# First layer: each graph's logits product over all 128 rows instead of its own 32

### What is the reference?

```python
feat_proj = (feats @ fc_w + fc_b).reshape(bs, n, HEADS, dim).transpose(0, 2, 1, 3)
q = feat_proj @ q_w + q_b
k = feat_proj @ k_w + k_b
logits = q + jnp.swapaxes(k, -1, -2)
masked = logits + (1.0 - adj_mat[:, None]) * NEG
masked = jax.nn.leaky_relu(masked, negative_slope=0.01)
attn = jax.nn.softmax(masked, axis=-1)
out = attn @ feat_proj
```

### Which lines change?

`lhs` becomes two tensors with a 128-row block for every graph of a group; GpSimd clears them once at the start. VectorE writes the 32 rows of each graph into that graph's own block, in four instructions instead of one. The logits matmul then contracts over all 128 partitions: the rows of the other three graphs meet zeros. The two tensors lie in space that the first layer did not use; the second layer's later weight loads wait for the last logits product as well.

```diff
@@ prepare_attention, gpsimd
         pool.memset(k.ones_rows[:, :], 1.0).then_inc(k.constants_set, 1)
+        for lhs in k.lhs:
+            pool.memset(lhs[:, :, :], 0.0).then_inc(k.lhs_cleared, 1)
@@ prepare_mlps, sync
+        sp.wait_ge(before["spread"], k.graphs)
         sp.wait_ge(before["feat_made"], k.graphs)
@@ attention, logits
-            rows = slice(W * q, W * (q + 1))
             for half in range(2):
                 hs = slice(half * H // 2, (half + 1) * H // 2)
-                mm = pe.matmul(z_ps[:, hs, :], rounded(lhs[rows, j, :]), rounded(keys[rows, j, hs, :]),
+                mm = pe.matmul(z_ps[:, hs, :], rounded(lhs[j][:, q, :]), rounded(keys[:, j, hs, :]),
                                start=True, stop=True)
@@ attention, halves
             wait(dve, spread, QUAD * (g - 1))
-            dve.tensor_scalar(rounded(lhs[:, j, :]), pair, k.is_query[:, 0:1], k.is_key[:, 0:1],
-                              ALU.mult, ALU.add).then_inc(lhs_made, 1)
+            after_last(dve, g, (k.lhs_cleared, 2))
+            for q in range(QUAD):
+                rows = slice(W * q, W * (q + 1))
+                last = dve.tensor_scalar(rounded(lhs[j][rows, q, :]), pair[rows], k.is_query[rows, 0:1],
+                                         k.is_key[rows, 0:1], ALU.mult, ALU.add)
+            last.then_inc(lhs_made, 1)
@@ lay_out
-    k.lhs = k.rounded_at("lhs", at["lhs"].again(), 2, P)
+    k.lhs = (k.rounded_at("lhs_0", at["xin"].again(), QUAD, P), k.rounded_at("lhs_1", at["w1_t"].again(), QUAD, P))
```

More of the change, by code:

```diff
@@ L1529, in lay_out @@
     k.always, k.constants_set, k.folded = k.sem("always"), k.sem("constants_set"), k.sem("folded")
-    k.bias_steps = k.sem("bias_steps")
+    k.bias_steps, k.lhs_cleared = k.sem("bias_steps"), k.sem("lhs_cleared")
     k.strip_made, k.late_set = k.sem("strip_made"), k.sem("late_set")
```

### Where does the old version spend its time?

How to read it: one execution, slowest core, us unless ns; L and a number is a source line. 1 busy time by engine, 2 the same in 40 slices (tenths; PEclk the granted TensorE clock), 3 DMA queues, 4 the chain that set the end, 5 groups by cost and what they waited for, 6 DMA issues and landing times.

```text
span 1501.7 us, 24651 instructions
## 1 busy us (share of the span) xinstructions
PE 1412.0 (94%) x8168; PEld 1086.0 (72%) x8168; DVE 1202.1 (80%) x2873; ACT 996.4 (66%) x1443; POOL 952.0 (63%) x747
## 2 busy tenths in 40 slices
PE   4999999999999999999979999999989888999995
PEld 3788888888888888888866666676656555677774
DVE  3888888888888888888845777777779998777776
ACT  1688888888888888888844444444444445477776
POOL 0778878878878878878755555556534443354544
PEclk8899999999999999999989999999989999999998
DMA  8100000000000000000000000000000000011112
GB/s 246 36 8 15 15 8 15 13 10 15 8 15 15 9 15 15 8 15 23 1 20 0 1 1 1 1 1 2 1 0 1 1 1 1 1 43 43 38 42 64
DMA packets 43583, 28.86 MB, mean 19 GB/s; under 512 B 3137, under 2 KB 39362, under 8 KB 43458
## 3 DMA queue, kind: packets, MB, share of 16 engines
q1 hardware_dynamic: 41442, 27.20, 6.3%
q10 hardware_dynamic: 2016, 0.08, 0.1%
HBM read 18.89 MB, written 8.39 MB: 18 GB/s over the span
## 4 chain that ended last, share of the span: by engine, by line
PE 65%; DVE 20%; issue 6%; POOL 5%; ACT 3%; DMA 1%; ACTq 0%; DVEq 0%; POOLq 0%
PE psum L617 10%; PE psum L929 7%; PE psum L603 5%; PE psum L1315 5%; PE psum L451 4%; PE psum L592 4%; PE psum L453 4%; PE psum L452 4%; PE psum L1316 4%; DVE softmax_words L743 3%; DVE softmax_words L776 3%; DVE x_all L436 2%; POOL norm_words L428 2%; PE psum L1308 2%; PE psum L1300 2%
## 5 line engine op out<-in xcount | busy, mean ns | idle before, releaser
L861 POOL TENSOR_TENSOR work<-work,softmax_words 128x1024 f32<-128x1024 f32 x128 | 242.9, 1898 | 137.9 <-DVE softmax_words L743 137.8
L617 PEld LDWEIGHTS psum<-work 128*128 128x128 f32 x2048 | 249.1, 192 | 12.0 <-ACT work L687 2.7
L617 PE MATMUL psum<-work 128*128 128x128 f32 x2048 | 250.3, 275 | 2.2 <-ACT work L687 2.2
L827 POOL TENSOR_TENSOR work<-work,softmax_words 128x1024 f32<-128x1024 f32 x128 | 243.2, 1900 | 4.3 <-DVE softmax_words L779 4.3
L743 DVE TENSOR_REDUCE softmax_words<-work 128x8 f32<-128x1024 f32 x128 | 155.9, 1218 | 66.3 <-ACT work L702 66.3
L428 POOL TENSOR_TENSOR norm_words<-norm_words,minus_half 128x4 f32<-128x4 f32 x64 | 65.0, 1015 | 196.2 <-DVE norm_words L415 196.2
L672 ACT ACTIVATE work<-psum 128x1024 f32<-128x1024 f32 x128 | 131.2, 1025 | 71.5 <-PE psum L617 71.4
L994 ACT ACTIVATE work<-work,rmsw 128x512 f32<-128x512 f32 x128 | 90.5, 724 | 119.7 <-DVE work L1031 119.5
L803 DVE TENSOR_TENSOR work<-psum,work 128x1024 f32<-128x1024 f32 x128 | 154.9, 1211 | 6.8 <-ACT work L695 4.9
L776 DVE TENSOR_REDUCE softmax_words<-work 128x8 f32<-128x1024 f32 x128 | 154.9, 1210 | 0.0
L656 ACT ACTIVATE work<-work 128x1024 f32<-128x1024 f32 x128 | 135.2, 1056 | 29.2 <-POOL work L861 27.0
(11 more groups left out here) (175 smaller groups left out, 3247.2 us busy)
## 6 DMA issues: line engine op xcount, KB each, us to landing
work<-in_adj SPq DMA_DIRECT2D x32, 256.0 KB, 2.7
out<-x_all SPq DMA_DIRECT2D x32, 256.0 KB, 2.3
work<-in_L_gnn_fc_w SPq DMA_DIRECT2D x1, 512.0 KB, 3.5
work<-in_L_gnn_fp_w SPq DMA_DIRECT2D x1, 512.0 KB, 6.1
x_all<-in_x SPq DMA_DIRECT2D x1, 512.0 KB, 7.4
work<-in_L_gnn_W SPq DMA_DIRECT2D x2, 256.0 KB, 3.1
work<-in_L_gnn_W SPq DMA_DIRECT2D x2, 128.0 KB, 3.0
eye_sb<-in_eye ACTq DMA_DIRECT2D x1, 64.0 KB, 3.9
```

Of the source, the lines that this page charges most:

```text
L617: mm = pe.matmul(out_ps[:, q, :], probs_t[r % 2][:, h, :], feat[:, r % 2, h, :], start=False, stop=(h == H - 1 and q == QUAD - 1))
L827: pool.tensor_tensor(score[:, r], score[:, r], recip[:, r % 2, :].unsqueeze(2).to_broadcast([P, H, P]), ALU.mult).then_inc(probs_made, 1)
L861: pool.tensor_tensor(score[:, r], score[:, r], neg_max[:, r % 2, :].unsqueeze(2).to_broadcast([P, H, P]), ALU.add).then_inc(shifted, 1)
```

### What were the times without the change?

| | before |
|---|---|
| time, median of 3 runs | 1502.88 us (1501.57 to 1504.33) |
| profiled execution: its time, its span | 1503.5 us, 1501.7 us |
| TensorE matmuls busy (PE) | 1412.0 us, 94% |
| VectorE busy (DVE) | 1202.1 us, 80% |
| ScalarE busy (ACT) | 996.4 us, 66% |
| GpSimd busy (POOL) | 952.0 us, 63% |
| 100 to 700 us, inside the first layer: mean busy PE, DVE, ACT, POOL | 97.99%, 86.75%, 84.49%, 81.21% |
| granted TensorE clock there | 1.00 of full speed |
| logits matmuls (L592), mean of one, number | 447 ns, 256 |

### Faster or slower?

New time over old: 1.0226, so slower.

The changed kernel takes 1537.39 us (1536.6 to 1538.17, 4 runs) beside 1503.61 us for the kernel before on the same chip: a ratio of 1.0226, 95% interval 1.0209 to 1.0244, so about 34 us slower.

The account below looks back on a forecast made before the run. It took VectorE's in-order work and its loop with GpSimd and ScalarE to bound the first layer: writes 0.75 to 0.96 us less at most 0.17, net 0.6 to 0.8 us over 32 groups, 19 to 25 us; 1522 us, range 1510 to 1531.

Parts of the forecast that it names:

- TensorE's gain would hardly count: First layer's logits: full-height products save TensorE about 1.1 us a group, but at most 0.17 us comes back.
- had TensorE set the pace: First layer: TensorE's stretch wins 1.1 us a group, writes cost 0.75 us; 1492 us; chance of faster 0.12.
- At most those 0.17 us a group: VectorE's wait for TensorE before the first queries-and-keys step: the most an earlier TensorE gives back.
- the writes lie on the path in full: VectorE's three extra left-side writes fall right ahead of the next mask add, without a wait between.
- The size of the writes: VectorE's three extra left-side writes per group, from PSUM with two column scalars, cost 0.75 to 0.96 us.
- The net: First layer, writes less TensorE's return: 0.6 to 0.8 us a group, over 32 groups 19 to 25 us slower.
- the memsets and the weight load would not matter: GpSimd's memsets and the later weight load were said to lie off the path; no size given.

### Why was the prediction right in its direction and too low in its size?

The main cause: on VectorE, four writes of 32 rows in place of one of 128 lengthen the way from the left side to the next add of the mask from 0.32 to 1.70 us in each group of four graphs, on the path that sets the pace; with these writes alone, the product left as it was, the kernel took 1542.38 us against 1502.96.

**That TensorE's gain would hardly count** held. The forecast put it at 0.39 us a graph for three graphs of each group; the traces have 0.35, 0.19 and 0.31 us for these three, from the transposes to the features, so the gain itself was put too high, 1.1 us a group (three times 0.39 is 1.17) instead of 0.85. With the full-height product alone and no more writes than before, which leaves out the separation of the graphs, the kernel took 1493.54 us, 9 us less, and a group 0.18 us less; had TensorE set the pace with these three graphs, as its stretch of the old chain of waits suggested, it would have been 32 groups times 0.85 us, 27 us. TensorE was busy 98% of that stretch, and yet a quicker TensorE shortened it by only 0.18 us a group. A loop of maximum, subtraction, exponential and leak through VectorE, GpSimd and ScalarE takes 5.27 us by itself in two of the four graphs of a group, before and in that run alike, and VectorE, which works in order, came to the queries and keys only 0.17 us ahead of TensorE's result. At most those 0.17 us a group were forecast to come back. In the changed kernel it was 0.24 us at that place, as the step now waits for nobody and starts 0.07 us before the one ahead of it has ended. Most of what TensorE won it spends standing still ahead of a group's first logits, 0.7 us a group.

**That the writes lie on the path in full** held too: with the writes alone a group took 1.40 us more, the 1.38 us by which they got longer.

**The size of the writes** is the step that failed. Three more writes were put at 0.75 to 0.96 us, from the spacing of neighbouring instructions that all start at partition 0 (0.25 us for steps of the second layer that read no PSUM, 0.32 us for the step here). In the changed kernel each write starts 32 partitions further down, and then it waits until the one before has ended: 0.40 to 0.43 us apart, and the add of the mask, back at partition 0, waits as well. Three writes at 0.32 us are 0.96 us; the four held starts add 0.42 us; together the 1.38 us measured. With four writes that all begin at partition 0, over 128 rows, the spacing fell to 0.32 us and the kernel to 1524.62 us; with four writes that all cover the first 32 rows, so that three graphs of each group lack their own queries, it was 1523.75 us. A group then takes 0.73 and 0.70 us more than before, inside the 0.6 to 0.8 us that were forecast, so the term left out was the changing start, not the number of rows. Whether the read or the write that starts elsewhere holds an instruction was not tried apart.

The Trainium skill, page VectorE: DVE Perf Modes, section Two Vector instructions with no wait between them, states as a model: an instruction whose input or output starts in another group of 32 partitions than the last read from, or the last output into, the same memory is held until every earlier one has finished. The traces here agree (1.70 us with changing starts, 1.28 without).

**The net**, forecast as 0.6 to 0.8 us a group and 19 to 25 us, came to 1.15 us a group and 34 us. That the memsets and the weight load would not matter held: the first step on the queries came at 26.5 us where it had come at 27.8, and what lies behind the last group took 773.7 us where it had taken 774.2.

### What carries over to other kernels?

A busy engine, even at 98%, need not set the pace: look at how long the loop that sets the pace waits for it where its result is taken (here 0.17 us a group on VectorE), for in this kernel that is about what speeding it up returned. A wait off that path says little: ScalarE waited 59.9 us between 100 and 700 us for TensorE's mix ahead of its copies of the features, 26.4 us with the full-height product alone, and a group was only 0.18 us shorter. Price an instruction that is split by partitions from instructions with the same change of start, not from neighbours that all begin at partition 0; if a split can't be avoided, full-height instructions with zeroing column scalars cost less than slices, 0.32 against about 0.42 us each here. And a gain on one engine that is paid for on another should be tried in halves: the product alone, with the graphs of a group left mixed, won 9 us, the writes alone lost 39.

### What did the runs show of the hardware that was not expected?

A VectorE write of 32 partitions takes as long as one of 128 (0.39 to 0.41 us either way), and costs more when its start moves: 0.40 to 0.43 us from start to start against 0.32, and 0.45 us instead of 0.32 for the next full-height instruction behind it (310.95 to 311.40 us). On TensorE, a pair of matmuls over 32 rows between matmuls over 128 cost 0.19 to 0.35 us more than a pair over 128 rows. The idle time of 0.17 us ahead of its weight loads went with full height; the 0.37 us behind them went only where something other than the features came next, and 0.33 us stayed where the features did.
